# Attention block: per-query maxima rounded to 16 bits before they are turned into rows

### What is the reference?

```python
xn = group_norm(xf, gamma, beta)                        # (16, 512, 1024), 32 groups
qkv = einsum('oc,bct->bot', w_qkv, xn) + b_qkv
q, k, v = split(qkv, 3, axis=1)                         # q and k scaled by 64 ** -0.25
w = softmax(einsum('bct,bcs->bts', q, k), axis=-1)      # 128 heads of 1024 x 1024
h = einsum('bts,bcs->bct', w, v)
h = einsum('oc,bct->bot', w_proj, h) + b_proj
return xn + h
```

### What does the change do?

The identity matrix becomes 16-bit. A new step on VectorE, `max_round`, scales the 128 x 16 block of maxima by -1/2048 and writes it as 16-bit numbers into a new tile `max_half`, behind the last reduction of the pair. The turn is a plain matmul of `max_half` with the 16-bit identity and waits for `max_round`. `max_finish` copies the turned rows instead of scaling them.

```diff
         max_all = sb("max_all", [P, 2, KT], f32)
+        max_half = sb("max_half", [P, 2, KT], f16)
         max_row = sb("max_row", [2 * KT, P], f16)
-        ident = sb("ident", [P, P], f32)
+        ident = sb("ident", [P, P], f16)
...
+        turned_max = side[0:2 * KT, 1, 1, 0:P]
...
+            def max_round(g):
+
+                dve.wait_ge(max_reduced, (g + 1) * KT)
+                nc.vector.tensor_scalar(max_half[:, :, :], max_all[:, :, :], -1.0 / MS, None,
+                                        ALU.mult).then_inc(max_rounded, 1)
+
             def max_finish(g, start=False):
                 dve.wait_ge(max_turned, g + 1)
                 if not start:
                     dve.wait_ge(max_stacked, 32 * g)
-                nc.vector.tensor_scalar(max_row[:, :], side[0:2 * KT, 1, 1, 0:P], -1.0 / MS, None,
-                                        ALU.mult).then_inc(max_scaled, 1)
+                nc.vector.tensor_copy(max_row[:, :], turned_max).then_inc(max_scaled, 1)
...
                     if r < KT - 1 and has_next:
                         max_reduce(g + 1, r + 1)
+                    if r == KT - 2 and has_next:
+                        max_round(g + 1)
...
                 if 5 <= k < 13:
                     max_reduce(0, k - 5)
+                if k == 13:
+                    max_round(0)
                 if k == 14:
                     max_finish(0, start=True)
...
             def max_turn(g):
-                pe.wait_ge(max_reduced, (g + 1) * KT)
-                nc.tensor.transpose(side[0:2 * KT, 1, 1, 0:P], max_all[:, :, :].rearrange("p h n -> p (h n)"),
-                                    ident[:, :]).then_inc(max_turned, 1)
+                pe.wait_ge(max_rounded, g + 1)
+                mm(turned_max, max_half[:, :, :].rearrange("p h n -> p (h n)"), ident[:, :], start=True,
+                   stop=True).then_inc(max_turned, 1)
```

More of the change, by code:

```diff
@@ L187, in attention_block_kernel @@
         max_reduced = sem("max_reduced")
+        max_rounded = sem("max_rounded")
         max_turned = sem("max_turned")
```

### What did one profiled run look like?

One profiled execution on the slowest core, in us unless ns is written; L12 is line 12 of the kernel. 1 busy time (PEld: TensorE's weight loads), 2 busy tenths in 40 slices (PEclk: granted clock), 3 DMA queues, 4 the chain that ended last, 5 costly groups with the idle time before them and its releaser, 6 DMA issues.

```text
span 3325.8 us, 74120 instructions
## 1 busy us (share of the span) xinstructions
PE 3295.2 (99%) x30912; PEld 1755.5 (53%) x30912; DVE 2636.1 (79%) x2306; ACT 2480.5 (75%) x2771; POOL 1661.1 (50%) x1136
## 2 busy tenths in 40 slices
PE   8899999999999999999999999999999999999999
PEld 3455555555555555555555555555555555555555
DVE  8878778787787877878787787877878778787786
ACT  4777777777777777777777777777777777777786
POOL 0634646345373554635546365463644636446364
PEclk9999999999999999999999999999999999999999
DMA  4123232242322322313223232233222332232221
GB/s 140 27 52 97 61 87 66 51 112 47 86 77 43 109 59 76 85 41 99 65 74 83 57 85 64 75 81 77 68 61 80 74 88 60 58 93 63 63 65 65
DMA packets 250319, 242.09 MB, mean 73 GB/s; under 512 B 159360, under 2 KB 159360, under 8 KB 249984
## 3 DMA queue, kind: packets, MB, share of 16 engines
q1 hardware_dynamic: 249984, 237.36, 28.0%
HBM read 69.22 MB, written 33.55 MB: 31 GB/s over the span
## 4 chain that ended last, share of the span: by engine, by line
PE 97%; DVE 1%; ACT 1%; issue 1%; DMA 0%; SPq 0%; DVEq 0%; ACTq 0%
PE sc L1040 13%; PE sc L1039 13%; PE proj L945 13%; PE proj L947 13%; PE proj L946 13%; PE o_acc L1060 10%; PE side L1018 8%; PE o_acc L1066 7%; PE o_acc L1054 3%; PE o_acc L1056 2%; DVE max_all L736 0%; ACT p L588 0%; PE sc L945 0%; DVE pl L753 0%; PE sc L947 0%
## 5 line engine op out<-in xcount | busy, mean ns | idle before, releaser
L588 ACT ACTIVATE p<-sc 128x1024 f32<-128x1024 f32 x1024 | 1049.6, 1025 | 752.8 <-PE sc L1040 741.3
L450 POOL TENSOR_TENSOR pl<-p,ph 128x1024 f16<-128x1024 f32 x252 | 541.9, 2151 | 1476.9 <-ACT ph L595 1348.2
L736 DVE TENSOR_REDUCE max_all<-side 128x2 f32<-128x2048 f32 x512 | 1169.2, 2284 | 38.1 <-PE side L1018 38.0
L595 ACT ACTIVATE ph<-p 128x1024 f16<-128x1024 f32 x1024 | 1082.4, 1057 | 24.4
L753 DVE TENSOR_TENSOR pl<-p,ph 128x1024 f16<-128x1024 f32 x772 | 1034.1, 1340 | 17.1 <-ACT ph L595 17.0
L1039 PE MATMUL sc<-q_cross,k_cross 128*128 128x512 f16 x2048 | 777.7, 380 | 8.4 <-ACT p L588 8.4
L1040 PE MATMUL sc<-q_main,k_main 65*128 65x512 f16 x2048 | 779.9, 381 | 0.0
L1060 PE MATMUL o_acc<-v,ph 128*128 128x129 f16 x6144 | 575.7, 219 | 0.0
L710 DVE SCALAR_TENSOR_TENSOR nat_l<-proj,bq,nat_h 128x512 f16<-128x512 f32 x248 | 186.2, 751 | 356.8 <-ACT nat_h L567 353.0
L1066 PE MATMUL o_acc<-v,pl 128*128 128x65 f16 x8192 | 415.1, 193 | 0.5 <-DVE pl L753 0.2
L1054 PE MATMUL o_acc<-v,ph 128*128 128x65 f16 x2048 | 400.9, 196 | 0.0
(11 more groups left out here) (137 smaller groups left out, 3873.5 us busy)
## 6 DMA issues: line engine op xcount, KB each, us to landing
x_sb<-x SPq DMA_DIRECT2D x64, 512.0 KB, 5.7
stage<-x SPq DMA_DIRECT2D x120, 256.0 KB, 5.3
y<-stage SPq DMA_DIRECT2D x120, 256.0 KB, 2.0
q_cross<-nat_h SPq DMA_DIRECT2D x128, 128.0 KB, 2.3
q_cross<-nat_l SPq DMA_DIRECT2D x128, 128.0 KB, 2.3
k_cross<-nat_l SPq DMA_DIRECT2D x128, 128.0 KB, 2.4
k_cross<-nat_h SPq DMA_DIRECT2D x128, 128.0 KB, 2.3
q_main<-nat_h SPq DMA_DIRECT2D x128, 128.0 KB, 2.4
```

Source lines behind the costliest of these rows:

```text
L588: nc.scalar.activation(p32[:, s % 2, :, :], sc[:, :, :], ACT.Exp, scale=1.0 / MS).then_inc(exp_done, 1)
L595: nc.scalar.activation(ph[:, s % RING, :, :], p32[:, s % 2, :, :], ACT.Copy).then_inc(ph_done, 1)
L736: nc.vector.tensor_reduce(max_all[:, :, n], side[:, :, :, :].rearrange("p h k t -> p h (k t)"), axis=AX.X, op=ALU.max).then_inc(max_reduce ...
```

### What were the times without the change?

| | |
|---|---|
| time, median of 3 runs | 3324.82 us (3324.72 to 3325.42) |
| profiled execution, own time | 3327.68 us |
| its span | 3325.8 us |
| TensorE matmul busy | 3295.2 us, 99% |
| VectorE busy | 2636.1 us, 79% |
| ScalarE busy | 2480.5 us, 75% |
| GpSimd busy | 1661.1 us, 50% |
| granted TensorE clock, mean | 0.998 |
| chain that ended last | PE 97%, DVE 1%, ACT 1%, issue 1% |

### What was expected?

TensorE, at 99% of the span, was taken to bound the kernel. 3324.8 us minus 3.4 for the cheaper turn plus 1.0 for VectorE delays gave 3322.4; predicted 3322.3 us, range 3320.0 to 3325.5.

### Did it help?

The edit hardly moved the run time (+0.43%).

| | before | after |
|---|---|---|
| median | 3325.28 us (6 runs) | 3340.28 us (6 runs, 3339.47 to 3340.74) |
| ratio to before | 1 | 1.0043, 95% interval 1.0033 to 1.0053 |
| profiled execution, own time / span | 3327.68 / 3325.8 us | 3339.47 / 3337.6 us |
| TensorE busy | 3295.2 us | 3304.1 us |
| VectorE busy | 2636.1 us | 2643.5 us |

The kernel became 15.0 us slower by the medians. The 2.4 us seem to come for the most part from the granted clock: among 25 later runs of the kernel before, the 16 with a mean of 0.999 took 3324.63 to 3326.37 us (median 3325.90) and the 9 with 0.998 took 3326.89 to 3327.80 (median 3327.60).

What follows compares the result with a forecast made beforehand.

Steps and rivals of the forecast that it cites:

- The term that failed: The turn on TensorE: 16-bit form at about 0.055 us instead of 0.11, with no further cost hidden around it.
- The saving: Cheaper turn on TensorE: 0.05 to 0.055 us less each, 64 times, about 3.4 us.
- The VectorE step: Rounding, about 0.16 us before each turn: delays TensorE only at 7 turns, about 0.2 us each, near 1 us.
- The rival named: VectorE's rounding delays every phase; TensorE pays 0.2 us 64 times, 3334 us; chance of over 0.2% slower 0.06.

### Why was the prediction wrong?

The forecast was 3322.3 us, a gain of less than 0.2%; measured were 3340.28 us against 3325.28, 0.43% slower.

**The main cause.** In TensorE's order the turn stands between two streams of matmuls that use the full array. As a 32-bit transpose it ran among them without a break: its weight load began with the last projection matmul, and the next score started 0.32 us after that matmul. With 16 columns of 16-bit weights the load began 0.31 us after the projection matmul, not with it, and the next score came at 0.47 us. That is 0.15 us lost in an ordinary phase and 0.24 us in the phases where a group-norm matmul follows the turn (0.47 to 0.71 us). From the fourth turn to the last the kernel fell back by 10.3 of the 11.8 us between the two traces, 0.17 us a turn; up to 0.4 of that is the VectorE step in the last three phases. The other 1.4 us were there by the fourth turn. (The 15.0 us between the medians are these 11.8 and 3.2 by which the two traced executions lay off their medians: the one before 2.4 us above, for the most part with a lower granted clock, the one after 0.8 us below.) The proof is the padding: with the same 16-bit block filled with zeros to 128 columns, and all else of the change in place, the load was hidden again and the kernel took 3327.70 us. With 96 columns it took 3327.61, with 64 it took 3341.38, all three on one chip. So it is the narrow width of the weights that costs, in every form that was run but the 32-bit transpose, and not the new VectorE step or the wait for it, which the padded kernels have too.

**What it is.** The runs show a cost at each change between narrow and full-width weights, about 0.1 us on each side of the turn: 0.31 us instead of 0.21 ahead of it, and 0.15 us instead of 0.05 behind it. Two narrow matmuls in succession had no gap between them. The step lies between 64 and 96 columns. This fits a switch of the array into column tiles and back; that a column tile is used is inferred from widths and gaps, and no record names the tile. The page "TensorEngine Tiling (Array Packing)" of the Trainium skill says in its section on key properties that changing the tiling mode drains TensorE, and in its section on performance considerations that column tiling is for 64 columns or fewer. The trace agrees with both, by the gaps and the widths just told. The same page's restrictions say that column tiling excludes the transpose mode with 32-bit input. The runs agree: a 16-bit transpose with 16 columns took 3339.49 us and a 32-bit matmul with 16 columns 3345.22 us, while the 32-bit transpose alone had no gap.

**The term that failed.** The prediction took the new turn's price from 16-bit matmuls of 129 columns, 0.057 us each, and said that no further cost was hidden around the turn. The 0.057 us was right for what it is: the padded turn held TensorE for 0.05 us. But those matmuls had weights of 128 columns and the turn has 16. The price was taken by the number of columns that stream through, and the width of the weights wasn't looked at. The neighbours' usual 0.21 to 0.22 us showed the absence of a gap for the 32-bit transpose only, and it was carried over to a form for which the trace had no row. The trace did have a warning: before the weight loads of the 64-row matmuls, which come in 512 groups of four, idle time is charged to "issue", 215 us in 502 places.

**The saving.** 3.4 us were expected from the cheaper turn, 0.05 us at each of 64. Where it could show, with the padded block, it was 0.05 us in 42 phases of 56 and nothing in the 14 in which a group-norm matmul follows the turn: 2.2 us in all over the 56. Against the kernel with the same VectorE step and the 32-bit transpose it is 2.2 us by the medians too (3329.89 to 3327.70). So the price was right and the number of turns at which it counts was not.

**The VectorE step.** About 1 us was expected, for seven turns at which TensorE waits; seven times the 0.2 us that were named is 1.4. The seven were counts of weight loads and matmuls together: before, TensorE's matmul waited at two turns (3.6 us) and its weight load at five. The step took 0.175 us (0.16 forecast) and cost nothing in the steady phases, as was said: with it and the 32-bit transpose the kernel lay 2.2 us behind at the fourth turn and 2.2 us at the 61st. The whole price was 3.8 us by the medians (3326.11 to 3329.89), 2.6 us by the traces' spans and 2.3 us against runs of the kernel before with the same mean clock. At the start 1.1 us came between the third and fourth turn, where the granted clock was lower than before (0.90 against 0.95 from 150 to 185 us). The rest came ahead of that: in the changed kernel a VectorE subtraction there took 3.12 us where it had taken 1.17, TensorE waited 2.0 us for the group means behind it, and the lag rose by 1.3 us from the second turn to the third. So this term was too low by 1.3 to 2.8 us, a small part of the miss. It also uses up what the cheaper turn brings: even the padded kernel is level with the one before.

**The rival named.** A rise to 3334 us through VectorE, 0.2 us in every phase, was given as the way to end slower. The time went beyond even that. The loss per phase, 0.17 us, is near the 0.2 by luck, for the cause is another: with the VectorE step alone no phase between the fourth turn and the 61st loses anything.

### What carries over to other kernels?

When a matmul is priced by another's row, match the shape of the stationary block as well as the moving one: on a TensorE that is 99% busy, one narrow matmul between full ones cost 0.1 us on each side here, on top of the 0.05 us for which it holds the engine. Look at whether the weight load starts with the matmul ahead of it; if it starts with its own matmul and the idle time says "issue", try padding the weights with zeros past 64 columns (96 and 128 did it here) before giving up the change. A step of 0.175 us on another engine that had 1 us of room cost nothing in the steady phases here, but shifted work in the first ones, where there was none. And where a difference is as small as 2 us in 3300, compare runs with the same mean granted clock.

### What did the runs show of the hardware?

- With 16 and 64 columns of 16-bit weights the weight load begins 0.31 us after the full-width matmul ahead of it; with 96 and 128 columns it begins together with that matmul, and the turn follows at 0.21 to 0.22 us.
- A 16 x 128 turn holds TensorE for 0.11 us as a 32-bit transpose (with 0.32 us from projection to score), 0.05 us as a padded 16-bit matmul (0.27), and as a 32-bit matmul it is two instructions with gaps ahead of and behind the pair but not inside it (0.64).
- A 16-bit transpose and a 16-bit matmul of 16 columns cost the same (3339.49 and 3340.28 us).
- The weight load of 96 columns took 0.12 us, of 128 columns 0.10, of 16 columns 0.09; its length did not decide whether it was hidden.
- One kernel's runs differ with the granted clock: 3324.63 to 3326.37 us at a mean of 0.999, 3326.89 to 3327.80 at 0.998.
